# A scan and mixture-of-experts kernel: one register load for two tiles, two tables, a new order of the front, weights on GpSimd

### Which function is being tuned?

```
# x: 2 x 2048 tokens x 256
state = tanh(state @ A.T + (x @ B.T)[t])             # scan over time
x = layernorm(x + layernorm(states @ C.T + D*x + x) * gamma + beta)
scores = sigmoid(x @ router.T)                       # 8 experts, in 2 groups of 4
# the better group by its two best (score + bias), and in it the 2 best experts
w = scores[the 2 experts]; w = w / (w.sum() + 1e-20)
routed = sum of w[e] * ((silu(x @ w_gate[e]) * (x @ w_up[e])) @ w_down[e])
shared = (silu(x @ sw_gate) * (x @ sw_up)) @ sw_down
out = layernorm(x + routed + shared)
```

### What does the change do?

The table is made twice: after group 6 for 16 tiles and after group 7 for the other 27; the tile stage starts on the first 16. Tiles use 12 slots in a ring and alternate banks from the first tile on. TensorE's register load reads the four expert numbers of two tiles at once, from a table in which a tile's two numbers lie side by side, and does so at every second tile. In the front the halves' orders change, the second normalization is split into `normed` (b) and `second_moments` (B), the sum Z of a group's first half moves ahead of the choice D, the projection of the next group follows the second `down` directly, and second banks are used for the odd `up` and `turn_x2` from group 3 on. `weigh` moves from VectorE to GpSimd, with the sum of 8 made in three additions and the reciprocal as a power of -1.

```diff
-    CHECKS = ((G - 1, L + 11),)
+    CHECKS = ((G - 2, 16), (G - 1, 27))
...
+        put(("A", 0), ("M", 0), ("r", 0), ("S", 0), ("b", 0), ("B", 0), ("R", 0))
...
-            on, end = p < G, p >= G
-            atoms = []
-            if on:
-                atoms.append([("M", p), ("r", p)])
-            atoms += [[("P", o)], [("Y", g, 0), ("T", g, 0), ("K", g, 0)], [("Y", g, 1), ("T", g, 1), ("K", g, 1)]]
-            atoms.append([("E", o)] + [("V", o, t) for t in range(T4)])
-            if on:
-                atoms.append([("S", p)])
-            atoms += [[("U", n), ("s", n)], [("L", g), ("H", n), ("Q", g)], [("U", n + 1), ("s", n + 1)]]
-            if on:
-                atoms.append([("B", p), ("R", p)])
-            if end:
-                atoms += [[("W", n), ("D", g)], [("H", n + 1)], [("w", g), ("Z", n)], [("P", g), ("W", n + 1)],
-                          [("E", g), ("Z", n + 1)] + [("V", g, t) for t in range(T4)]]
-            else:
-                atoms += [[("W", n), ("H", n + 1)], [("D", g), ("w", g)], [("W", n + 1)]]
+            places = [("E", o)] + [("V", o, t) for t in range(T4)]
+            turn = [[("Y", g, half), ("T", g, half), ("K", g, half)] for half in range(2)]
+            up = [[("U", n), ("s", n)], [("L", g), ("Q", g)], [("U", n + 1), ("s", n + 1)]]
+            if p < G:
+                atoms = [[("M", p), ("r", p)], [("P", o)], *turn, places, [("S", p)], *up, [("b", p)], [("H", n)], [("W", n)],
+                         [("B", p), ("R", p)], [("Z", n)], [("H", n + 1)], [("W", n + 1)]]
                 if p + 1 < G:
                     atoms.append([("A", p + 1)])
-                atoms += [[("X", p, 0), ("X", p, 1)], [("Z", n)], [("Z", n + 1)]]
+                atoms += [[("D", g), ("w", g)], [("X", p, 0), ("X", p, 1)], [("Z", n + 1)]]
+            else:
+                atoms = [[("P", o)], *turn, places, *up, [("N", 0)], [("H", n), ("W", n)], [("H", n + 1)], [("Z", n), ("W", n + 1)],
+                         [("D", g), ("P", g)], [("Z", n + 1)], [("w", g), ("E", g)] + [("V", g, t) for t in range(T4)], [("N", 1)]]
             return atoms
...
-            loads(c)
-            for it in iterations(c):
-                put(*it)
+        put(*[("ld", j) for j in range(NT)])
+        for it in iterations():
+            put(*it)
...
-        return j % 2 if j >= BEFORE_LAST else 0
-    def same_bank_before(j):
-        return next((i for i in range(j - 1, -1, -1) if tile_bank(i) == tile_bank(j)), None)
-    NEAR, WIDE = 6, 14
+        return j % 2
+    RING = 12
 
     def slot_of(j):
-        return j % NEAR if j < BEFORE_LAST else NEAR + (j - BEFORE_LAST) % WIDE
+        return j % RING
 
     def use_of(j):
-        return sum(1 for i in range(j) if slot_of(i) == slot_of(j))
-    slots_used = sorted(set(slot_of(j) for j in range(NT)))
+        return j // RING
...
+        def x2_turn(g, half):
+            return (bank[1] if half and g >= 3 else ps_x2)[:, :].bitcast(F16).rearrange("p (a k t) -> p a k t", a=2, k=KT)
+        def ps_gu(n):
+            return bank[0] if n % 2 and n >= 7 else bank[6]
...
-                    if j == BEFORE_LAST:
-                        sp.wait_ge(up_done, 2 * G)
-                        sp.wait_ge(logits_done, G)
+                    if j == 0:
+                        sp.wait_ge(up_done, 2 * (G - 1))
+                        sp.wait_ge(logits_done, G - 1)
...
+                    pe.wait_ge(x2_kept, 2 * g + half if g < 3 else 2 * g + half - 1)
...
+                    pe.wait_ge(h_done, n if n < 7 else n - 1)
...
-            pair = {j: [] for j in range(NT)}
+            pair = {}
 
             def know(j):
 
-                pair[j].append(pe.value_load(tabE[0:1, len(pair[j]), j:j + 1], min_val=0, max_val=E - 1))
+                n = min(2, starts[check_of[j] + 1] - j)
+                _, values = nc.values_load_multi_w_load_instructions(tabE[0:1, j:j + n, :].rearrange("p j r -> p (j r)"),
+                                                                     engines=(mybir.EngineType.PE,), min_val=0, max_val=E - 1)
+                for i in range(n):
+                    pair[j + i] = values[2 * i:2 * i + 2]
 
             def up_tile(j):
 
                 if j == starts[check_of[j]]:
                     pe.wait_ge(table_ready, check_of[j] + 1)
                     know(j)
-                    know(j)
-                if j == BEFORE_LAST:
+                if j == 0:
                     pe.wait_ge(scaled1, T4 * G)
                     pe.wait_ge(h_done, 2 * G)
                     pe.wait_ge(zbase_done, 2 * G)
+                    pe.wait_ge(slots_ready, G)
...
-                            if m == 3 and j + 1 < starts[check_of[j] + 1]:
+                            if r == 0 and m == 3 and (j - starts[check_of[j]]) % 2 and j + 1 < starts[check_of[j] + 1]:
                                 know(j + 1)
...
+            def second_moments(g):
+                par = g % 2
...
+                if g:
+                    dve.wait_ge(gates_ready, g)
...
-            def weigh(g):
-                done = g * WEIGH_STEPS
-                def then(ins):
-                    nonlocal done
-                    done += 1
-                    ins.then_inc(weigh_step, 1)
-                    dve.wait_ge(weigh_step, done)
-                tiles_ = slice(g * T4, (g + 1) * T4)
-                then(ts(score[:, :, :], th[:, tiles_, :], 0.5, 0.5, ALU.mult, ALU.add))
-                then(tt(score[:, :, :], score[:, :, :], kept[:, :, :], ALU.mult))
-                then(reduce(total[:, 0, :], score[:, :, :], AX_X, ALU.add))
-                then(ts(total[:, 1, :], total[:, 0, :], 1e-20, u_inv[:, 0:1], ALU.add, ALU.mult))
-                then(nc.vector.reciprocal(total[:, 0, :], total[:, 1, :]))
-                tt(rows[:, tiles_, GATES:GATES + E], score[:, :, :], total[:, 0, :].unsqueeze(2).to_broadcast([P, T4, E]), ALU.mult
-                   ).then_inc(gates_ready, 1)
-                assert done == (g + 1) * WEIGH_STEPS, done
...
+                elif kind == "B":
+                    second_moments(n)
...
+            def weigh(g):
+                done = g * WEIGH_STEPS
+                def then(ins):
+                    nonlocal done
+                    done += 1
+                    ins.then_inc(weigh_step, 1)
+                    pool.wait_ge(weigh_step, done)
+                tiles_ = slice(g * T4, (g + 1) * T4)
+                sums = score2[:, :, :]
+                pool.wait_ge(kept_ready, g + 1)
+                then(nc.gpsimd.tensor_scalar(score[:, :, :], th[:, tiles_, :], 0.5, 0.5, ALU.mult, ALU.add))
+                then(nc.gpsimd.tensor_tensor(score[:, :, :], score[:, :, :], kept[:, :, :], ALU.mult))
+                then(nc.gpsimd.tensor_tensor(sums[:, :, 0:4], score[:, :, 0:4], score[:, :, 4:8], ALU.add))
+                then(nc.gpsimd.tensor_tensor(sums[:, :, 4:6], sums[:, :, 0:2], sums[:, :, 2:4], ALU.add))
+                then(nc.gpsimd.tensor_tensor(total[:, 0, :], sums[:, :, 4], sums[:, :, 5], ALU.add))
+                then(nc.gpsimd.tensor_scalar(total[:, 1, :], total[:, 0, :], 1e-20, u_inv[:, 0:1], ALU.add, ALU.mult))
+                then(nc.gpsimd.tensor_tensor(total[:, 0, :], total[:, 1, :], negone[:, :], ALU.pow))
+                nc.gpsimd.tensor_tensor(rows[:, tiles_, GATES:GATES + E], score[:, :, :],
+                                        total[:, 0, :].unsqueeze(2).to_broadcast([P, T4, E]), ALU.mult).then_inc(gates_ready, 1)
+                assert done == (g + 1) * WEIGH_STEPS, done
```

More of the change, by code:

```diff
@@ L59, in ssm_moe_kernel @@
     NS_ = 2 * G
-    BEFORE_LAST = starts[-2]
     ENDS = []
@@ L75, in put, with iterations @@
             seq.extend(tokens)
-        def iterations(c):
-            j0, j1 = starts[c], starts[c + 1]
-            for i in range(j0, j1 + 8):
+        def iterations():
+            for i in range(NT + 8):
                 def of(name, lag):
-                    return [(name, i - lag)] if j0 <= i - lag < j1 else []
+                    return [(name, i - lag)] if 0 <= i - lag < NT else []
                 out = of("gp", 1) + of("u", 1) + of("us", 1) + of("uh", 1) + of("v", 2) + of("ve", 2) + of("t", 0) + of("te", 0)
@@ L85, in iterations @@
                 z, y = i - 3, i - 4
-                if j0 <= z < j1 and ENDS[end_of[z]][-1] == z:
+                if 0 <= z < NT and ENDS[end_of[z]][-1] == z:
                     out.append(("rr", end_of[z]))
-                if j0 <= y < j1 and ENDS[end_of[y]][-1] == y:
+                if 0 <= y < NT and ENDS[end_of[y]][-1] == y:
                     out += [("o", j) for j in ENDS[end_of[y]]] + [("os", j) for j in ENDS[end_of[y]]]
[L90 to L95, removed]
+                yield out
         steps = [("scan", i) for i in range(L)]
@@ L104, in plan @@
         scan(4)
-        put(("A", 0), ("M", 0), ("r", 0), ("S", 0), ("B", 0), ("R", 0))
+        put(("A", 0), ("M", 0), ("r", 0), ("S", 0), ("b", 0), ("B", 0), ("R", 0))
         scan(4)
@@ L112, in plan @@
```

(84 more changed lines are left out.)

### What did one profiled run look like?

One profiled execution on the slowest core, in us unless ns is written; L12 is line 12 of the kernel. 1 busy time (PEld: TensorE's weight loads), 2 busy tenths in 40 slices (PEclk: granted clock), 3 DMA queues, 4 the chain that ended last, 5 costly groups with the idle time before them and its releaser, 6 DMA issues.

```text
span 429.4 us, 7668 instructions
## 1 busy us (share of the span) xinstructions
PE 304.7 (71%) x2237; PEld 234.1 (55%) x2237; DVE 234.7 (55%) x928; ACT 153.1 (36%) x354; POOL 138.3 (32%) x237
## 2 busy tenths in 40 slices
PE   6889979857467656765380687887887787787760
PEld 5789879756355645554350355555555455455440
DVE  3569766574847484748559134544544544544550
ACT  2454154541413132333420133543443443443440
POOL 2120121331515070606123004344344344344462
PEclk9999999997976696669565579999999999999995
DMA  5989000020202020202022741323333333310000
GB/s 183 287 267 368 15 0 2 25 77 0 102 0 102 0 102 0 101 2 101 0 102 100 223 129 51 99 85 103 99 92 94 94 92 95 100 63 24 18 27 3
DMA packets 21001, 36.80 MB, mean 86 GB/s; under 512 B 3028, under 2 KB 9693, under 8 KB 20960
## 3 DMA queue, kind: packets, MB, share of 16 engines
q1 hardware_dynamic: 16336, 23.50, 18.5%
q0 software_dynamic: 4624, 12.79, 8.0%
HBM read 20.00 MB, written 17.71 MB: 88 GB/s over the span
## 4 chain that ended last, share of the span: by engine, by line
PE 59%; DVE 14%; issue 11%; ACT 5%; SPq 5%; DMA 3%; POOL 1%; POOLq 1%; DVEq 0%
PE bank L657 19%; PE bank L678 9%; PE bank L605 5%; PE bank L549 4%; PE bank L552 4%; PE bank L511 4%; PE bank L617 4%; SPq L415 3%; PE bank L516 3%; PE bank L628 2%; PE bank L564 2%; PE bank L669 2%; ACT xT L798 2%; DVE w L1002 2%; DVE rows L1176 1%
## 5 line engine op out<-in xcount | busy, mean ns | idle before, releaser
L657 PE MATMUL bank<-w,xTt 128*128 x516 | 81.4, 285 | 35.1 <-issue 30.2
L657 PEld LDWEIGHTS bank<-w,xTt 128*128 128x128 f16 x516 | 41.4, 100 | 79.1 <-issue 74.8
L1195 DVE SCALAR_TENSOR_TENSOR th_<-bank,tw,tsg 128x128 f32<-128x128 f32 x86 | 26.2, 347 | 79.7 <-ACT tsg L822 79.7
L1371 POOL TENSOR_TENSOR rstd<-mv,eps 128x2 f32<-128x2 f32 (+2 forms) x38 | 9.5, 250 | 169.4 <-DVE mv L988 88.1
L1404 POOL DMA_INDIRECT out_dram<-xT,where x43 | 44.0, 1023 | 56.8 <-ACT xT L834 50.1
L822 ACT ACTIVATE tsg<-bank,g_un 128x256 f32<-128x256 f32 x43 | 20.4, 473 | 101.6 <-PE bank L657 101.6
L617 PE MATMUL bank<-wd,h 128*128 128x256 f32 x64 | 24.2, 517 | 32.6 <-DVE rows L1176 32.6
L678 PE MATMUL bank<-wd,thT 128*128 x172 | 46.7, 394 | 0.2 <-ACT thT L828 0.2
L1390 POOL DMA_INDIRECT xs_dram<-rows,slot_i x32 | 33.0, 1032 | 30.0 <-DVE slot_i L1083 13.2
L511 PE MATMUL bank<-xT,BT 128*128 128x128 f32 x256 | 39.6, 277 | 0.0
L798 ACT ACTIVATE xT<-bank 128x1024 f16<-128x1024 f16 x16 | 16.4, 1022 | 57.8 <-PE bank L564 57.8
(11 more groups left out here) (180 smaller groups left out, 529.7 us busy)
## 6 DMA issues: line engine op xcount, KB each, us to landing
xT<-xs_dram SPq DMA_DIRECT2D x43, 262.0 KB, 2.8
rows<-in_L_attn_x_dram SPq DMA_DIRECT2D x7, 512.0 KB, 7.4
xs_dram<-cmp SPq DMA_DIRECT2D x1, 3144.0 KB, 13.9
wd<-in_L_ffn_w_down_dram SPq DMA_DIRECT2D x1, 1024.0 KB, 9.7
out_dram<-xT,where POOLq DMA_INDIRECT x43, 2.5
rows<-in_L_attn_x_dram SPq DMA_DIRECT2D x2, 256.0 KB, 3.2
xs_dram<-rows,slot_i POOLq DMA_INDIRECT x32, 3.1
xs_dram<-cmp SPq DMA_DIRECT2D x1, 262.0 KB, 15.2
```

What stands on the lines that cost most here:

```text
L657: last = pe.matmul(ps_tu(j)[:, r, :, :].rearrange("p w i -> p (w i)"), xTt[:, j % 2, 2 * px + k, :], w16[:, pw, bass.ds(e, 1), k, :, :].re ...
L1195: stt(th_[:, j % 2, r, :], ps_tu(j)[:, r, 1, :], tw[:, j % 4, r:r + 1], tsg[:, j % 2, r, :], ALU.mult, ALU.mult).then_inc(th_ready, 1)
```

### How long did it take before?

| | before |
|---|---|
| time, median of 3 | 430.86 us (430.64 to 433.51) |
| profiled execution, time and span | 431.19 us, 429.4 us |
| busy TensorE / VectorE / ScalarE / GpSimd | 304.7 / 234.7 / 153.1 / 138.3 us |
| mean granted TensorE clock | 0.882 |
| chain that ended last | TensorE 59%, VectorE 14%, issue 11% |

### Did it help?

Faster: a run takes 15.0% less time than it did.

The changed kernel takes 365.75 us (median of 10 runs, 363.95 to 369.23) against 430.72 us before (10 runs, 427.84 to 433.51): ratio 0.8503, 95% interval 0.8469 to 0.8537. The predicted 392 us, range 381 to 408, was 26 us too long: right in direction, and 39 us counted where 65 went. One of the four runs with the weights back on VectorE (see Experiments) fell in a slower state of the chip, 436.5 us at a granted clock of 0.642, and is left out of its time.

A forecast was written before the change was run, and what follows sets the result against it. TensorE was taken to set the pace in the tile stage and to wait on VectorE at the turn and in the front. Gains of 19, 8 and 12 us made 39: 431 - 39 = 392 us, range 381 to 408.

The forecast's parts named there:

- The front: In the groups before the tile stage: sum ahead of choice, projection beside it; 2.5 us for each of some five groups, 12.
- VectorE would be close to its own limit: In the front: VectorE gets near its limit, so part of TensorE's 5.82 us wait returns behind the projection; 2.5 us a group counted.
- The weights on GpSimd: In the front: the weights, 1.2 us from 184.17 to the start of the sum, leave VectorE.
- The turn: Between front and tile stage: first table a group earlier, second (7 to 8 us) still ahead of first tile's gating; 8 us gained.
- The tile stage: In 43 tiles: register-load gaps total 31 us; three quarters go, some 21 us after allowance, counted as 19 because of ScalarE's copy.
- one gap would stay where four were: In the tile stage: loading four numbers every second tile leaves one gap, if of the size of one (0.39 or 0.34 us).

### Why was the prediction wrong?

**The main cause.** The order of the front. With only the old order of the front put back the changed kernel took 395.72 us, 30.0 more; with only the new order put into the kernel before it took 402.24 us against 430.52, 28.3 less. Both ways it is almost half of the 65 us, and the largest part. By the traces it works through the choice of experts, 2.8 us on VectorE in a chain of small operations. Before, the choice, the weights and the sum stood ahead of the last `down` of a group, and TensorE waited for them 20.5 us in the four middle groups. Now the choice runs beside that `down` and the next projection. The order is several moves at once, and the move of the choice was not tried alone.

**The front was forecast at 12 us and gave 41.9.** The step that failed is the size of this term: 2.5 us off each of some five groups, less than half of a wait of 5.82 us, since VectorE would be close to its own limit and part of the wait would return behind the projection. The mechanism, the sum ahead of the choice and the projection beside it, was right. But four middle groups fell by 7.7 us each, from 22.3 to 14.6: TensorE's idle time in a group by 4.5 us (8.3 to 3.9) and its busy time, at the same number of matmuls, by 3.2 us (14.0 to 10.8). Three things were missing. They overlap and do not add up.

- Most of the wait went, and little came back. The wait for the sum was 5.1 us a group; the wait for the gating product that stands ahead of the last `down` now is 1.3 us, 1.43 at most. VectorE had room: it was busy for 14.2 of 22.3 us, and is for 13.1 of 14.6. The order alone brought a group from 22.3 to 17.6 us, and by about 4 us where the granted clock was the same as before (22.6 to 18.8 us at 0.73, 22.0 to 17.8 at 0.81).
- The clock was left out. Behind the long wait of each group the granted clock had been at the lower level, 1.2 GHz (the last `down` took 2.05 us, and takes 1.13 now), and in the groups at 0.73 in the mean again in `up` (twelve matmuls 2.74 us, now 1.47). It was 0.73 to 0.81 in the mean and is 1.00 in three of the four groups now, 0.89 in the other. With 20 matmuls whose result nobody reads put into that wait in each of five groups of the kernel before, and nothing else changed, the clock rose to 0.92, a group fell by 1.6 us and the kernel by 5.3 us, to 424.86. The Trainium skill's page "TensorE: Matmul & The Clock Gate", section "What's actually happening", says that the array starts out throttled and that activity releases it; by that rule, added work can shorten a kernel, and this run agrees.
- The second banks were counted as nothing. With one bank each for `up` and `turn_x2` the changed kernel took 374.56 us, 8.8 more, and a group 1.8 us more. One bank belongs to the order, which puts the residual step, 1.7 us on VectorE, ahead of the gating product that frees the single bank of `up`. The other takes a wait that the kernel before had too, for ScalarE's copies of the transposed rows (4.8 us in four groups, 2.9 now). And 4.6 of the 7.3 us in the four groups are TensorE's busy time at a lower clock.

**The weights on GpSimd** were counted as leaving VectorE, which was right: with them back on VectorE the changed kernel took 370.55 us, 4.8 more, about 1.1 us a group for six operations that took 1.24 us. The granted clock was 0.89 to 0.90 in these groups, so this run does not tell VectorE's share from the clock's.

**The turn was forecast at 8 us, and 7.5 were measured** between the last sum of the front and the first tile's gating product, 18.04 to 10.52 us, by the two traces. The reason given holds there: rows and first multiplications come early, and the second table, 8.5 us where 7 to 8 were estimated, still stands ahead of the first tile on VectorE. The first table, 7.3 us, is not free either: TensorE waits 3.53 us for the gating product behind it. That wait falls in the last group, ahead of the stretch measured, so the two tables are worth less than the 7.5 us. One table instead of two was not tried alone.

**The tile stage was forecast at 19 us and gave 17.8; that it came so near is luck.** Two loads of one number a tile, put back alone, cost 15.3 us (381.09), of which 14.6 in the tile stage, so the cause is right; the other 3.2 us of the stage are not the loads', and what they are stays open. But it was said that one gap would stay where four were, of the size of one. The load of four numbers leaves a gap of 1.28 us, nearly the sum of four small gaps (1.46 us). What the gaps show is less than what a load costs: the twelve matmuls of a tile take 2.41 us from their first start to the next operation's with two loads, 1.31 without, 2.77 with one load of four (the trace of the kernel with the loads put back, and that of the changed kernel; over the tiles of the stage the medians are 2.42, 1.32 and 2.80). So a load of one costs 0.55 us, one of four 1.46 (equal to the sum of the four gaps by chance), and two tiles save 4 x 0.55 - 1.46 = 0.7 us, 0.36 a tile, 15.5 in 43. Two errors, the load's size and what a gap leaves out, nearly cancelled.

**The sum.** Undoing parts one at a time gives 30.0 for the order, 15.3 for the loads, 8.8 for the banks and 4.8 for the weights, 58.9 of 65 us; the parts overlap in the front, and the tables were read from the traces alone. The range ended at 381 us since the front's term was set at less than half of the wait without a row that said so, and since no term stood for the clock.

### What carries over to other kernels?

When an order change takes a wait off the busiest engine, price the new period (the time of one group) by what each engine needs in it at the full clock (here VectorE's 13 us and TensorE's 10.5 against a group of 22), and not by a share of the wait. A long chain of small operations belongs beside the other engine's longest independent stretch; look for it first, and give the buffers that the new order holds longer a second copy. Measure a register load from the start of one matmul to the start of the next, since the gap in the profile shows only a part of it: 1.28 of 1.46 us for the load of four numbers, and 0.40 and 0.35 of 0.55 us for loads of one.

### What did the runs show of the hardware?

A register load of four numbers on TensorE cost 1.46 us of its time where one of a single number cost 0.55 us: one load for four numbers saved a third, not three quarters. What makes it so dear was not tried. And a kernel with 100 matmuls more in TensorE's waits ran 1.2% shorter (ratio 0.9878, 0.984 to 0.9916), with a granted clock of 0.88 to 0.92 in the middle groups instead of 0.73 to 0.81.
